# A vision block with product-key experts: gated products and similarities kept out of VectorE's way, one-hot rounds ahead of each share of experts

### Which function is being tuned?

```python
# h: 592 tokens x 256, after patch embedding and windowed attention; x = layernorm(h)
q   = (x @ w_queries.T).reshape(b, t, 2, 4, 32)          # two query halves, 4 heads
sim = jnp.einsum('btphn,hkpn->pbthk', q, keys)           # 128 keys per half and head
sx, ix = top_k(sim[0], 8); sy, iy = top_k(sim[1], 8)
scores, pos = top_k((sx[..., :, None] + sy[..., None, :]).reshape(b, t, h, 64), 8)
indices = take_along_axis(ix * 128 + iy, pos)            # 32 of 4096 experts per token
ew  = silu(x . down_embed[indices]) * softmax(scores)
experts = einsum('bthk,bthkd->btd', ew, up_embed[indices])
mlp = (silu(x @ w_gate.T) * (x @ w_up.T)) @ w_down.T
out = h + mlp + experts
```

### What was edited?

**Similarities.** `keys_bd` (2 x 128 x 512) becomes `keys_pairs` (2 x 128 x 256), which holds for each pair of heads only their own 64 rows. `sims(j)` is now four matmuls of 64 rows and 256 columns, two for each query half; the two of a half stand in different halves of the array's rows and write different banks. One increment tells of all four. **Gated product.** The up block goes to banks 0-1 and `sg` has two buffers (the second lies in `rows`); the wait for `gu_done` stands ahead of the up block of the next segment, and of group 18, which is the first group to use banks 0-1. From group 16 on three pairs of banks are in turn. **Exp.** One for tiles 0 to 3 ahead of group 18, one for tile 4 behind the last group. **VectorE's order.** Logits of tiles 0 to 3 in one instruction; then similarities of tile 4, weights of tiles 0 to 3, four slots, best pairs and logits of tile 4; its places stand behind round 9 and its weights behind round 11. Slot `i + 3` is built behind product `i` (from 5 on). **TensorE's expert stage.** Each round stands ahead of the share of experts, and the matmuls of line 1088 are a function `opened`, ahead of the round. SP waits for `gu_done` too before it loads the residual rows.

```diff
+FREE_FROM = EX - 1
+GATED = 16
+EXP_AT = 18
-        sg = slots[:, 6 * D:6 * D + T]
+        sg = (slots[:, 6 * D:6 * D + T], rows[:, 0:T])
+        def dense_bank(e):
+            return 2 + 2 * (e % 2) if e < GATED else (2, 4, 0)[(e - GATED) % 3]
@@ SP
             sp.wait_ge(pe_s, EX)
+            sp.wait_ge(gu_done, IC)
@@ ScalarE
-                    if j == TILES - 1 and i == 5:
-                        act.wait_ge(lg_ready, TILES)
-                        nc.scalar.activation(ex[:, :, :, :], ex[:, :, :, :], ACT.Exp).then_inc(lg_exp, 1)
+                    if e == EXP_AT:
+                        act.wait_ge(lg_ready, 1)
+                        nc.scalar.activation(ex[:, 0:IC], ex[:, 0:IC], ACT.Exp).then_inc(lg_exp, 1)
...
-                    if j >= 1:
-                        act.wait_ge(gu_done, j)
+                    if j >= 2:
+                        act.wait_ge(gu_done, j - 1)
...
+            act.wait_ge(lg_ready, 2)
+            nc.scalar.activation(ex[:, IC:TILES], ex[:, IC:TILES], ACT.Exp).then_inc(lg_exp, 1)
@@ VectorE
+            for j in range(IC):
+                best_keys(j, 0)
+                best_keys(j, 1)
+                best_pairs(j)
+                if j == IC - 1:
+                    logits(0, IC)
+                places(j)
+                gated_product(j)
+            best_keys(IC, 0)
+            best_keys(IC, 1)
+            weights(0, IC, 1)
             for i in range(RING):
                 build_slots(i)
+            best_pairs(IC)
+            logits(IC, TILES)
...
-                elif RING <= i < len(rounds) - RING:
-                    build_slots(i + RING)
+                elif RING < i < len(rounds) - RING + 1:
+                    build_slots(i + RING - 1)
+                if i == 9:
+                    places(IC)
+                elif i == 11:
+                    weights(IC, TILES, 2)
@@ TensorE
-            def sims(j, p):
+            def sims(j):
                 if j >= 1:
-                    pe.wait_ge(sim_read, 2 * (j - 1) + p + 1)
-                mm(ps[:, 6 + p, :], qT[:, p, j * 128:(j + 1) * 128],
-                   keysBD[:, p, :, :].rearrange("p h k -> p (h k)"), start=True, stop=True).then_inc(pe_sim, 1)
+                    pe.wait_ge(sim_read, 2 * j)
+                for p in range(2):
+                    for i in range(2):
+                        own = slice(2 * FN * i, 2 * FN * (i + 1))
+                        last = mm(ps[:, 6 + i, p * 2 * NK:(p + 1) * 2 * NK],
+                                  qT[own, p, j * 128:(j + 1) * 128], keys2[own, p, :], start=True, stop=True)
+                last.then_inc(pe_sim, 1)
...
-                    if j >= 1 and i < 2:
-                        pe.wait_ge((gate_act, gu_done)[i], j)
+                    if j >= 1 and i == 0:
+                        pe.wait_ge(gate_act, j)
+                    if e == GATED + 2:
+                        pe.wait_ge(gu_done, IC)
...
-                        pe.wait_ge(sil_ready, e - 1)
+                        pe.wait_ge(sil_ready, e - 1 if e < GATED + 3 else e - 2)
...
-                    pe.wait_ge(sil_ready, e)
-                    gated(4, (up_hi, up_lo), j, pe_gu)
+                    if j >= 1:
+                        pe.wait_ge(gu_done, j)
+                    gated(0, (up_hi, up_lo), j, pe_gu)
...
-                    if j >= 1:
-                        hi = EX * (i + 1) // n_r
-                        experts(j - 1, done, hi, n_g)
-                        done = hi
+                    if j >= 1 and i == 0:
+                        opened(j - 1)
                     w = min(ROUND, valid(j) - i * ROUND)
                     pe.wait_ge(slots_ready, n_p + 1)
-                    if n_p == 1:
-                        pe.wait_ge(sil_ready, EX - 1)
+                    if n_p < 2:
+                        pe.wait_ge(sil_ready, FREE_FROM + n_p)
...
                     last.then_inc(pe_p, 1)
                     n_p += 1
+                    if j >= 1:
+                        hi = EX * (i + 1) // n_r
+                        experts(j - 1, done, hi, n_g)
+                        done = hi
+            opened(TILES - 1)
             experts(TILES - 1, 0, EX, n_p)
```

More of the change, by code:

```diff
@@ L708, in build_slots, with best_keys, best_pairs @@
                     .broadcast_to([128, c, 2 * Q, EX, 2]), ALU.mult), slots_ready)
[L710 to L720, removed]
+            def best_keys(j, p):
+                dve.wait_ge(pe_sim, j + 1)
+                simv = ps[:, 6:8, p * 2 * NK:(p + 1) * 2 * NK].rearrange("p a (h k) -> p a h k", h=2)
+                behind()
+                for hh in range(FH):
+                    chain(nc.vector.max(top[:, p, hh, :], simv[:, hh // 2, hh % 2]))
+                behind()
+                for hh in range(FH):
+                    chain(nc.vector.max_index(topi[:, p, hh, :], top[:, p, hh, :], simv[:, hh // 2, hh % 2]),
+                          sim_read if hh == FH - 1 else dve_chain)
+            def best_pairs(j):
                 behind()
@@ L760, in _ @@
                                               over[:, :, :], ALU.max))
[L762 to L779, removed]
@@ L789, in _, with gated_product @@
[L789 to L793, removed]
+            def gated_product(j):
+                dve.wait_ge(gate_act, j + 1)
+                dve.wait_ge(pe_gu, j + 1)
+                chain(nc.vector.scalar_tensor_tensor(halves(actT[:, j, :]), halves(sg[j % 2]), WSCALE,
+                                                     ps[:, 0:2, 0:HALF], ALU.mult, ALU.mult), gu_done)
@@ new lines, in logits, with weights @@
+            def logits(lo, hi):
+                behind()
+                chain(nc.vector.tensor_tensor(ex[:, lo:hi], best[:, lo:hi],
+                                              best[:, lo:hi, :, 0:1].broadcast_to([128, hi - lo, FH, TOPK]),
+                                              ALU.subtract), lg_ready)
+            own = con[:, C_QUAD:C_QUAD + Q].unsqueeze(1).unsqueeze(3).broadcast_to([128, TT // 2, Q, 2])
+            def weights(lo, hi, n_exp):
+                dve.wait_ge(lg_exp, n_exp)
+                exf = ex[:, lo:hi].rearrange("p j h k -> p (j h) k")
+                denf = den[:, lo:hi].rearrange("p j h -> p (j h)")
+                behind()
+                chain(nc.vector.tensor_reduce(denf, exf, AX.X, ALU.add))
+                behind()
+                chain(nc.vector.reciprocal(denf, denf))
+                behind()
+                chain(nc.vector.scalar_tensor_tensor(exf, exf, WSCALE,
+                                                     denf.unsqueeze(2).broadcast_to([128, (hi - lo) * FH, TOPK]),
+                                                     ALU.mult, ALU.mult))
+                behind()
+                wj = ex[:, lo:hi].rearrange("p j h k -> p j (h k)")
+                chain(nc.vector.tensor_copy(pack[:, lo:hi, 2, :], wj))
+                behind()
+                chain(nc.vector.tensor_tensor(pack[:, lo:hi, 3, :], wj, pack[:, lo:hi, 2, :], ALU.subtract))
+                behind()
+                chain(nc.vector.transpose(packT[:, lo:hi].rearrange("p j a t -> p (j a t)"),
+                                          pack[:, lo:hi].rearrange("p j a s -> p (j a s)")))
+                behind()
+                for j in range(lo, hi):
+                    for a in range(2):
+                        chain(nc.vector.tensor_tensor(wsel[:, j, :, a], own,
+                                                      by_pairs(packT[:, j, 2 + a, :]).unsqueeze(2)
+                                                      .broadcast_to([128, TT // 2, Q, 2]), ALU.mult))
@@ L1053, in _ @@
                         for n, (half, src, k) in enumerate(parts):
-                            last = mm(ps[:, 2 + 2 * (e % 2) + a, 0:HALF], half[:, (e // 2) % SPLITS, k, own],
+                            last = mm(ps[:, dense_bank(e) + a, 0:HALF], half[:, (e // 2) % SPLITS, k, own],
                                       src[:, k, a * HALF:(a + 1) * HALF], start=(n == 0), stop=(n == len(parts) - 1))
@@ L1057, in _ @@
                     if e == 1:
-                        sims(0, 0)
-                        sims(0, 1)
+                        sims(0)
                     e += 1
```

57 lines of the change are left out of this document (25 added, 32 removed).

### What did one profiled run look like?

How to read it: one execution, slowest core, us unless ns; L and a number is a source line. 1 busy time by engine, 2 the same in 40 slices (tenths; PEclk the granted TensorE clock), 3 DMA queues, 4 the chain that set the end, 5 groups by cost and what they waited for, 6 DMA issues and landing times.

```text
span 267.8 us, 4922 instructions
## 1 busy us (share of the span) xinstructions
PE 239.0 (89%) x1992; PEld 203.7 (76%) x1992; DVE 183.6 (69%) x467; ACT 62.9 (23%) x116; POOL 54.7 (20%) x71
## 2 busy tenths in 40 slices
PE   0897976788868898999999899899899999999996
PEld 0895745677633797988989799788688888888763
DVE  0947297877876099999999998899967766511100
ACT  3701035353661531312213744000000000000000
POOL 5024065124242540523224420000000000000000
PEclk9999999999986999999999999999999999999999
DMA  7980000311003351152062600200000000000000
GB/s 231 389 273 0 0 1 2 111 54 33 21 24 94 102 176 39 51 187 80 2 184 90 196 3 2 91 2 0 0 22 0 0 22 0 7 15 0 20 2 12
DMA packets 14806, 17.01 MB, mean 63 GB/s; under 512 B 848, under 2 KB 12992, under 8 KB 14784
## 3 DMA queue, kind: packets, MB, share of 16 engines
q1 hardware_dynamic: 13776, 15.70, 18.1%
q10 hardware_dynamic: 1008, 1.00, 1.1%
HBM read 15.48 MB, written 1.21 MB: 62 GB/s over the span
## 4 chain that ended last, share of the span: by engine, by line
PE 50%; DVE 40%; ACT 3%; issue 3%; ACTq 1%; POOL 1%; DVEq 0%
PE ps L1091 21%; PE ps L1054 9%; PE ps L1113 4%; DVE big L818 4%; DVE topi L719 4%; PE ps L846 3%; PE ps L921 3%; DVE late L704 3%; DVE top L716 3%; PE ps L995 2%; DVE big L570 2%; PE ps L1088 2%; DVE xn L530 2%; PE ps L871 2%; DVE slots L700 2%
## 5 line engine op out<-in xcount | busy, mean ns | idle before, releaser
L1091 PE MATMUL ps<-ue,big 128*128 128x256 f32 (+1 forms) x320 | 72.3, 381 | 1.4 <-DVE big L818 1.4
L1091 PEld LDWEIGHTS ps<-ue,big 128*128 128x128 f32 (+1 forms) x320 | 57.2, 182 | 12.1 <-DVE big L818 1.8
L1054 PE MATMUL ps<-hn_hi,de_hi 128*128 128x296 f32 x128 | 40.7, 318 | 2.1 <-ACT big L497 1.1
L818 DVE TENSOR_TENSOR big<-ps,big 128x1024 f32<-128x1024 f32 (+1 forms) x19 | 22.7, 1197 | 26.9 <-PE ps L1113 26.2
L1054 PE MATMUL ps<-hn_lo,de_hi 128*128 128x296 f32 x128 | 38.4, 300 | 0.0
L1054 PE MATMUL ps<-hn_hi,de_lo 128*128 128x296 f32 x128 | 38.2, 299 | 0.0
L497 ACT ACTIVATE big<-ps 128x592 f32<-128x592 f32 x32 | 21.1, 665 | 44.5 <-PE ps L1054 44.4
L1054 PEld LDWEIGHTS ps<-hn_hi,de_hi 128*128 128x128 f32 x128 | 24.1, 188 | 4.5 <-DVE actT L765 1.9
L1054 PEld LDWEIGHTS ps<-hn_lo,de_hi 128*128 128x128 f32 x128 | 24.1, 188 | 1.2 <-issue 1.2
L1054 PEld LDWEIGHTS ps<-hn_hi,de_lo 128*128 128x128 f32 x128 | 24.1, 188 | 0.0
L704 DVE TENSOR_TENSOR late<-eqx,wsel 128x2048 f16<-128x2048 f16 (+1 forms) x19 | 22.7, 1197 | 0.7
(11 more groups left out here) (127 smaller groups left out, 378.5 us busy)
## 6 DMA issues: line engine op xcount, KB each, us to landing
de<-in_down_t SPq DMA_DIRECT2D x16, 256.0 KB, 2.9
ue<-in_up_e SPq DMA_DIRECT2D x4, 1024.0 KB, 6.3
big<-in_patches SPq DMA_DIRECT2D x6, 296.0 KB, 5.5
big<-in_w_tok ACTq DMA_DIRECT2D x6, 128.0 KB, 5.7
big<-in_w_qkv SPq DMA_DIRECT2D x1, 768.0 KB, 9.0
h_scratch<-big SPq DMA_DIRECT2D x5, 111.0 KB
late<-in_keys_bd SPq DMA_DIRECT2D x1, 512.0 KB, 9.8
downT<-in_wdown_t SPq DMA_DIRECT2D x1, 512.0 KB, 9.3
```

The source lines that it names most:

```text
L818: chain(nc.vector.tensor_tensor(dst, pv, dst, ALU.mult), g_ready)
L1054: last = mm(ps[:, 2 + 2 * (e % 2) + a, 0:HALF], half[:, (e // 2) % SPLITS, k, own], src[:, k, a * HALF:(a + 1) * HALF], start=(n == 0), st ...
L1091: last = mm(acc, sil[:, e, j * 128:j * 128 + Q * v], ue[:, e, :], start=False, stop=(e == EX - 1))
```

### What were the times without the change?

| | us |
|---|---|
| median of 3 runs (270.18 to 270.84) | 270.3 |
| the profiled execution's own time | 269.71 |
| its span, first to last instruction | 267.8 |
| first group of the dense stage starts | 89.4 |
| first round of the expert stage starts | 166.8 |
| mean granted TensorE clock | 0.987 of 2.4 GHz |

### What did the forecast say?

VectorE was taken to bound the dense stage. Expert stage 2.9 us sooner, 1.2 back for the clock, 0.7 lost in the expert stage: -1.0 from 269.71 gives 268.7, plus 0.6 for the median, 269.3 us; range 266.0 to 271.3.

### Did it help?

New time over old: 0.9893, so faster.

| | before | after |
|---|---|---|
| median of 6 runs | 270.24 us | 267.56 us |
| span of the profiled execution | 267.8 | 267.2 |
| dense stage, first group to first round | 77.45 | 73.71 |
| last gated product ends, from the first group | 51.36 | 50.62 |
| expert stage, first round to end of last share | 98.46 | 99.32 |

The ratio is 0.9893 with a 95% interval of 0.9857 to 0.9929, so 1.1% faster. The forecast of 269.3 had the way and the range right, and too small a gain.

The account below looks back on a forecast made before the run.

Parts of the forecast that it names:

- Similarities: Dense stage, TensorE: four 256-column matmuls take 1.0 us instead of 1.71, bounds 0.85 and 1.71; segment becomes 10.84.
- VectorE bounds the dense stage: Dense stage: the chain runs through VectorE, tile period 11.87 us, against TensorE's own 11.55 a segment.
- Collisions: Dense stage: GpSimd's splits hold up VectorE instructions at or near `places`, 2.7 us over four tiles, bounds 0 and 4.
- VectorE's tile: Dense stage: the logits leave VectorE's tile, 0.88 us less, so 10.99 a tile.
- The wait at group 18: TensorE reaches group 18 at 137.5 and waits 3.3 us in one piece for the gated product of 140.8.
- The clock: Behind the group 18 wait: 2.4 us at half pace, 1.2 us lost, bounds nothing and 3.4.
- The expert stage: TensorE waits 2.15 us for slot 4 at round 4, the 1.41 at 194.40 goes; net 0.7 us lost.
- Exp: First Exp falls into the group 18 wait, third bank pair covering the rest; second hidden by ten rounds, costing nothing.
- Rival 1: The clock does not fall at the wait ahead of group 18: 268.1 us; chance 0.24.
- Rival 5: The similarities' row halves run in turn, `sims` stays 1.71, no clock falls: 268.8 us; chance 0.05.
- Rival 4: Groups 18 to 21: the wait brings the clock down as long as earlier, price 3.4, 271.5 us; chance 0.09.
- longer than any pause shown: Group 18: the 3.3 us wait exceeds any pause the rows show at full clock, so the clock was taken to fall.

Follow-up runs that it names:

- h1_sims_whole: Changed kernel with tile 1 alone in the old share-before-round order, and similarities undone to two 128-row, 512-column matmuls; ratio to the kernel before 0.9853.
- a_gp_sliver: Changed kernel with GpSimd's splits cut to 4 of 256 columns from the fifth pair on; ratio to the kernel before 0.9887.
- b_sims_rows: Kernel before with the row-tiled similarities alone; ratio to the kernel before 1.0064.
- a_wait_back: Changed kernel with TensorE again waiting for the gated product ahead of each segment's second group; ratio to the kernel before 1.0052.
- a_sims_whole: Changed kernel with similarities undone to two matmuls of 128 rows and 512 columns; ratio to the kernel before 1.0015.
- b_expert_new: Kernel before with the new expert-stage order alone (round ahead of share, slot i + 3 behind product i); ratio to the kernel before 1.0029.
- h3_gp_later: Changed kernel with tile 1 alone in the old share-before-round order, and each pair of GpSimd's splits one group later; ratio to the kernel before 0.9892.

### Why was the prediction right in kind and short in size?

- *Similarities:* taken as 1.0, they cost TensorE 1.26, and its segment is 11.10 and not 10.84. Their own worth in the changed kernel is 1.3 (h1_sims_whole), and less than nothing in the kernel before.
- *VectorE bounds the dense stage:* right. With GpSimd out of its way the product came 1.77 and 2.71 earlier; with TensorE's work shorter alone it did not.
- *Collisions:* the term was 2.7 and measured 1.8. I put the pairs that follow a segment's first two groups on `places`, at 26.2, 37.3 and 48.6 after the first group. They came at 27.1, 38.2 and 49.3. Those beside tiles 0 to 2 (16.0, 27.1, 38.2) started 0.07 to 0.09 behind the end of `pack` and held nothing; only the last met `pack`, since the wide logits had pushed it back by 0.3. My times were good to a us, and the outcome changes over a tenth, so that the loss was smaller and not larger than forecast was luck.
- *VectorE's tile* without collisions was put at 10.99, and that was right: it is 11.09 from product to product with a cast that loses 0.10, and 11.01 and 10.99 in a_gp_sliver.
- *The wait at group 18:* taken as 3.3, it was 1.53. The product came 0.8 earlier than forecast, for that reason, and TensorE 1.0 later (49.1 behind the first group, not 48.1): five `sims` cost 1.3 more than forecast, less the 0.3 of a wait for tile 3's searches that did not come.
- *The clock:* 1.2 was charged behind that wait, and it stayed at 1.00 there. This term and the collisions are the terms that were mis-sized: -2.9 with 0.9 less for collisions and 0.1 more for the rest of the tiles is -3.7, and the dense stage gained 3.74 with no clock term behind it. The mechanism was real, but in the changed kernel's variants its place was the wait for slot 4, where I had not looked for it, and in b_sims_rows and a_wait_back the first wait for a gated product. It costs 1.7 in the profiled executions of a_sims_whole, a_gp_sliver and a_wait_back and nothing in that of the changed kernel.
- *The expert stage:* 0.7 lost was forecast, 0.86 measured, with both waits as described (2.15 taken, 1.97 seen). The 0.28 more ahead of the second product was not in the sum, so that the total comes so near is in part luck. *Exp* and the second pair of table loads were hidden, as said.
- Rival 1, no fall of the clock, came nearest, 268.1 against 267.56. Rival 5 falls by the 1.26. Rival 4's fall of the clock was seen, in other places.

How much of the changed kernel's median the clock takes can be read from the record. In the profiled executions the mean granted clock follows the time at the lower level: 0.987 goes with 6.8 us (the fall of the earlier trace rows alone), 0.981 with 10.2 (one fall more, or a longer first one as in the profiled execution of the changed kernel), 0.975 with 13.6. Four of the changed kernel's six executions are at 0.987, among them the two that make the median, so they had no fall behind slot 4. Of a_sims_whole's ten and a_gp_sliver's six not one is at 0.987.

What stays open: why the clock falls behind the same 1.97 us wait in some kernels and executions and not in others.

### What carries over to other kernels?

Before shortening one engine's work, ask what its pace triggers: here GpSimd starts when TensorE ends a pair, and 0.4 us less TensorE work per tile made VectorE's last product 2.1 us later, part of it by way of a fallen clock. Give a shared result a buffer or bank of its own before tuning the pace; only then did the shorter similarities pay. And when two halves of a pipeline swap order, look at the first turn, where nothing is ahead yet: one tile in the old order was worth two thirds as much again as the whole change.

### What did the runs show of the hardware that was not expected?

- GpSimd's cast and subtraction hold VectorE's casts and scalar operations on small tiles (a cast of 64 elements 1.27 in place of 0.20, a shift of 32 elements 1.25 in place of 0.18), as well as two-operand ones. MAX8 and FIND_INDEX8 were never held, nor the gated product with one operand in PSUM (0.76 beside GpSimd's 1.28), and a reduction kept its 0.42 beside a cast. What VectorE had begun first was not held either: a slot product of 0.68 at 153.22 in the changed kernel kept its length when a subtraction began 0.01 behind it. The Trainium skill ("SBUF — State Buffer", section "SBUF: two separate sides") has the rule of one shared pair of ports, held for a whole instruction; the trace agrees. The page names operations with two SBUF inputs, or in a mode that takes both ports, as those that need the pair, and the held and the free ones here can be read so; that the small casts and shifts run in such a mode no row shows.
- A wait of 1.97 with two of 0.83 and 0.25 ahead of it brought the granted clock down in three profiled executions (a_sims_whole, a_gp_sliver, a_wait_back), and not in that of the changed kernel, nor in that of b_expert_new (1.97 behind 0.55 and 0.25). A single wait of 2.51 (b_sims_rows) and one of 2.42 (a_wait_back), in the middle of dense groups, brought it down as well. A single 3.11 in h3_gp_later, ahead of group 18, did not: the granted clock stayed at 1.00, and the 14 groups behind it took the usual 23 us. So the length of one wait alone does not tell, and my step from "longer than any pause shown" to a fallen clock had no ground.
- Two row halves of 64 rows at once cost TensorE 1.26 against 1.71 for the same columns in turn, a factor of 1.36 and not 2. By the records alone (1.14 against 1.88) it would be 1.65; the pauses of 0.1 ahead of them and behind are in none of the records.
